# First attention: normalisation of x moved to ScalarE, its copies of transposed weights regrouped, row statistics set apart

## What was changed

ScalarE normalises x, as rstd * x + shift with shift = -mean * rstd, where VectorE did it with one tensor_scalar. GpSimd forms the shift in two more small operations, and does the whole of inv_std after its four subtractions, where it stood behind the first. It adds `bo` to x for sequence `it+2`, no longer `it+3`. ScalarE copies the third and fourth groups of transposes before its first exponential; they stood between the exponentials. On VectorE the two parts of the row statistics stand apart, with the maxima between, and the statistics of the updated x follow one step later.

```diff
@@ SyncE, load_x @@
-                at_least(sp, a["ln"], it - 1)
+                at_least(sp, a["stats"], 2 * it - 2)
@@ GpSimd, inv_std @@
-                pool.tensor_tensor(rstd[:, par:par + 1], mv[:, par, 1:2], powers[:, 2:3], ALU.add).then_inc(s["rstd"], 1)
-                pool.wait_ge(s["rstd"], 2 * it + 1)
-                pool.tensor_tensor(rstd[:, par:par + 1], rstd[:, par:par + 1], powers[:, 1:2], ALU.pow
-                                   ).then_inc(s["rstd"], 1)
+                r, m = rstd[:, par:par + 1], shift0[:, par:par + 1]
+                pool.tensor_tensor(r, mv[:, par, 1:2], powers[:, 2:3], ALU.add).then_inc(s["rstd"], 1)
+                pool.tensor_tensor(m, nought[:], mv[:, par, 0:1], ALU.subtract).then_inc(s["rstd"], 1)
+                pool.wait_ge(s["rstd"], 4 * it + 1)
+                pool.tensor_tensor(r, r, powers[:, 1:2], ALU.pow).then_inc(s["rstd"], 1)
+                pool.wait_ge(s["rstd"], 4 * it + 3)
+                pool.tensor_tensor(m, m, r, ALU.mult).then_inc(s["rstd"], 1)
@@ GpSimd, attn0 @@
                 if live(it, B):
                     shift(0)
-                if live(fur, B):
-                    inv_std(fur, 1 - par, a)
-                if live(it, B):
-                    shift(1)
...
                 if live(it, B):
-                    shift(2)
-                    shift(3)
+                    for j in range(1, NB):
+                        shift(j)
                 if live(fur, B):
-                    add_bo(fur)
+                    inv_std(fur, 1 - par, a)
+                if live(far, B):
+                    add_bo(far)
@@ ScalarE @@
+            def normalise0(k, par):
+
+                act.wait_ge(a["rstd"], 4 * k + 4)
+                at_least(act, a["xcT_pe"], k - 1)
+                act.activation(xn[:, par, :], xs[:, bass.ds(k, 1), :].rearrange("l o d -> l (o d)"), ACT.Identity,
+                               bias=shift0[:, par:par + 1], scale=rstd[:, par:par + 1]).then_inc(a["ln"], 1)
...
-                if live(it, B):
-                    exponent(0)
+                if live(far, B):
+                    normalise0(far, par)
                 if live(prv, B):
                     copy_probs(2)
-                if live(it, B):
+                    copy_probs(3)
+                if live(it, B):
+                    exponent(0)
                     exponent(1)
-                if live(prv, B):
-                    copy_probs(3)
-                if live(it, B):
                     exponent(2)
@@ VectorE, attn0 @@
                 if live(it, B):
-                    add_bias(0)
+                    sum_bias(0)
+                if live(it - 3, B):
+                    stats_of(it - 3, a)
+                if live(it, B):
+                    maxima(0)
                 if live(fur, B):
                     dve.wait_ge(x0_in[npar], half * 16 + (32 + 16 * par))
                     row_stats(fur, npar, a)
                 if live(it, B):
-                    add_bias(1)
+                    sum_bias(1)
+                if live(fur, B):
+                    row_mean(fur, npar, a)
+                if live(it, B):
+                    maxima(1)
                 if live(nxt, B):
                     additive_mask(nxt, half + par, npar)
                 if live(it, B):
-                    add_bias(2)
-                if live(fur, B):
-                    normalise(fur, npar, a, "xcT_pe", (a["rstd"], 2), rstd)
-                if live(it, B):
-                    add_bias(3)
+                    for j in range(2, NB):
+                        sum_bias(j)
+                        maxima(j)
...
-                    stats_of(old, a)
```

More of the change, by code:

```diff
@@ L158, in build @@
         bias_t = w1_t[:, 0:2 * H * S].rearrange("l (p h s) -> l p h s", p=2, h=H)
-        stats = sb("stats", [128, 6])
+        stats = sb("stats", [128, 2, 6])
         mv = sb("mv", [128, 2, 2])
@@ L165, in build @@
         rstd = sb("rstd", [128, 2])
+        shift0 = sb("shift0", [128, 2])
+        nought = sb("nought", [128, 1])
         powers = sb("powers", [128, 3])
@@ L462, in _ @@
                 pool.memset(powers[:, n:n + 1], power).then_inc(powers_set, 1)
-            pool.wait_ge(powers_set, 3)
+            pool.memset(nought[:], 0.0).then_inc(powers_set, 1)
+            pool.wait_ge(powers_set, 4)
             pool.memset(work[0:S, 0:2 * H * VP], 0.0).then_inc(consts_set, 1)
@@ L519, in attn0 @@
             def attn0(it, half, par):
-                nxt, fur = it + 1, it + 3
+                nxt, far, fur = it + 1, it + 2, it + 3
                 npar = 1 - par
@@ L560, in _ @@
             pool.wait_ge(bo_set, 1)
-            add_bo(0)
             staged(pool, B, attn0, ahead=3)
@@ L1079, in attn0 @@
                              ).then_inc(a["v"], 1)
+                if live(far, B):
+                    normalise0(far, par)
+                if live(prv, B):
+                    copy_probs(2)
+                    copy_probs(3)
                 if live(it, B):
                     exponent(0)
-                if live(prv, B):
-                    copy_probs(2)
-                if live(it, B):
                     exponent(1)
-                if live(prv, B):
-                    copy_probs(3)
-                if live(it, B):
                     exponent(2)
@@ L1303, in row_stats, with row_mean @@
             def row_stats(it, par, s):
-                dve.bn_stats(stats[:], xs[:, bass.ds(it, 1), :].rearrange("l o d -> l (o d)")).then_inc(s["stats"], 1)
+                dve.bn_stats(stats[:, par, :], xs[:, bass.ds(it, 1), :].rearrange("l o d -> l (o d)")).then_inc(s["stats"], 1)
+            def row_mean(it, par, s):
                 dve.wait_ge(s["stats"], 2 * it + 1)
+                at_least(dve, s["rstd"], 4 * it - 4)
                 dve.memset(settle[:], 0.0)
[L1309 to L1317, removed]
+                dve.bn_aggr(mv[:, par, :], stats[:, par, :]).then_inc(s["stats"], 1)
             def attn0(it, half, par):
@@ L1321, in attn0, with sum_bias @@
                 npar = 1 - par
-                def add_bias(j):
+                def sum_bias(j):
                     s = sc[:, par, HB * j:HB * j + HB, :]
@@ L1330, in add_bias, with maxima @@
                                       bias_t[:, par, HB * j:HB * j + HB, :], ALU.add).then_inc(a["biased"], 1)
+                def maxima(j):
                     dve.wait_ge(a["biased"], NB * it + j + 1)
-                    dve.reduce_max(mx[:, par, HB * j:HB * j + HB], s, AX_X).then_inc(a["max"], 1)
+                    dve.reduce_max(mx[:, par, HB * j:HB * j + HB], sc[:, par, HB * j:HB * j + HB, :], AX_X
+                                   ).then_inc(a["max"], 1)
                 if live(it, B):
-                    add_bias(0)
+                    sum_bias(0)
[3 more added lines that the diff above has]
+                    maxima(0)
                 if live(fur, B):
@@ L1373, in _ @@
             row_stats(0, 0, a)
-            normalise(0, 0, a, "xcT_pe", (a["rstd"], 2), rstd)
+            row_mean(0, 0, a)
             dve.wait_ge(w_in, 32)
@@ L1408, in _ @@
             staged(dve, B, attn0, ahead=3)
+            stats_of(B - 1, a)
             scales(f, 1, a["row_stats"], True)
```

## The computation

```python
# x (32,128,128), ctx (32,120,128), bias (32,16,128,120), mask (32,1,128,120); 16 heads of 8 columns
def layernorm(x):
    m = mean(x, -1); v = var(x, -1)
    return (x - m) / sqrt(v + 1e-5)
q = layernorm(x) @ Wq + bq; k = ctx @ Wk + bk; v = ctx @ Wv + bv      # split into heads
s = einsum('bhld,bhsd->bhls', q, k) * 8**-0.5 + bias
p = softmax(where(mask == 0, -inf, s), -1)
x = x + tanh(g_xattn[0]) * (einsum('bhls,bhsd->bhld', p, v) @ Wo + bo)
# then: ternary feed-forward, second attention (heads of 64), 8 experts with top-1 routing
```

## Where the time went without the edit

| | |
|---|---|
| time, median of 3 runs | 988.97 us (982.70 to 989.96) |
| the profiled execution | 990.14 us, span 988.4 us |
| TensorE busy | 852.4 us, 86% of the span |
| VectorE busy | 736.9 us, 75% |
| ScalarE busy | 539.0 us, 55% |
| GpSimd busy | 478.3 us, 48% |
| first attention alone, 60 to 320 us: TensorE, VectorE | 221.0, 234.6 us of 260 |
| the same: ScalarE, GpSimd | 159.9, 177.5 us of 260 |

### Its profile

The page is one execution under the profiler, slowest core; times in us unless marked ns, Lnnn a source line. Parts: engine busy times, 40 slices in busy tenths (PEclk is TensorE's granted clock), DMA queues, the critical chain, the costliest instruction groups (busy, mean ns, idle before and its releaser), DMA issues.

```text
span 988.4 us, 28737 instructions
## 1 busy us (share of the span) xinstructions
PE 852.4 (86%) x8588; PEld 675.6 (68%) x8589; DVE 736.9 (75%) x1938; ACT 539.0 (55%) x1159; POOL 478.3 (48%) x753
## 2 busy tenths in 40 slices
PE   0687888888887799599999999999999997299995
PEld 0365565556565477489998989898999986156663
DVE  3698999989997577568888888888888885244442
ACT  1265666656665455267666666676666664023321
POOL 2466666676667222314354555554544554223443
PEclk9899999999999799899999999999999998589998
DMA  6455555554554200000000000000000002222221
GB/s 175 111 137 128 134 133 140 133 142 125 137 138 145 70 0 0 6 8 7 7 17 17 18 16 16 16 16 13 16 16 16 12 12 96 71 62 66 70 66 26
DMA packets 107044, 62.59 MB, mean 63 GB/s; under 512 B 77529, under 2 KB 102620, under 8 KB 106864
## 3 DMA queue, kind: packets, MB, share of 16 engines
q1 hardware_dynamic: 103488, 55.59, 22.2%
q0 software_dynamic: 2784, 6.33, 1.9%
q10 hardware_dynamic: 720, 0.00, 0.0%
HBM read 54.38 MB, written 7.97 MB: 63 GB/s over the span
## 4 chain that ended last, share of the span: by engine, by line
PE 46%; issue 22%; POOL 13%; DVE 12%; DMA 2%; ACT 2%; SPq 2%; DVEq 1%; POOLq 1%; ACTq 0%
PE bank L876 6%; PE bank L846 5%; POOL b_t L527 4%; PE bank L998 4%; PE bank L848 4%; PE bank L847 4%; PE bank L1009 3%; DVE mx L1503 3%; PE bank L822 3%; PE bank L841 3%; PE bank L781 3%; PE bank L900 3%; PE bank L790 2%; POOL rstd L500 2%; DVE b_t L1506 1%
## 5 line engine op out<-in xcount | busy, mean ns | idle before, releaser
L555 POOL TENSOR_TENSOR b_t<-b_t,rden 128x480 f32<-128x480 f32 x128 | 125.2, 991 | 205.5 <-DVE rden L1301 205.3
L527 POOL TENSOR_TENSOR b_t<-b_t,mx 128x480 f32<-128x480 f32 x128 | 126.2, 987 | 87.9 <-DVE mx L1332 87.5
L1128 ACT COPY prT<-bank 120x512 f32<-120x512 f32 x128 | 68.9, 590 | 100.7 <-PE bank L841 100.7
L1061 ACT ACTIVATE b_t<-b_t 128x480 f32<-128x480 f32 x128 | 77.6, 606 | 67.0 <-POOL b_t L527 66.7
L1506 DVE TENSOR_TENSOR b_t<-bank,mx 128x480 f32<-128x480 f32 x128 | 84.2, 658 | 12.8
L1329 DVE TENSOR_TENSOR b_t<-bank,w_t 128x480 f32<-128x480 f32 x128 | 83.4, 652 | 13.4 <-PE bank L696 13.1
L1055 ACT COPY prT<-bank 120x512 f32<-120x512 f32 x128 | 71.3, 583 | 31.5 <-PE bank L707 31.5
L846 PE MATMUL bank<-xcT_hi,w_hi 128*128 128x256 f32 (+1 forms) x256 | 80.0, 313 | 8.1 <-DVE r_lg L1535 2.9
L1332 DVE TENSOR_REDUCE mx<-b_t 128x4 f32<-128x480 f32 x128 | 83.6, 653 | 4.4
L1503 DVE TENSOR_REDUCE mx<-bank 128x4 f32<-128x480 f32 x128 | 83.1, 649 | 3.4 <-PE bank L822 3.4
L1296 DVE TENSOR_REDUCE den<-b_t 128x4 f32<-128x480 f32 x128 | 81.6, 637 | 0.5 <-ACT b_t L1134 0.5
(11 more groups left out here) (229 smaller groups left out, 2147.4 us busy)
## 6 DMA issues: line engine op xcount, KB each, us to landing
w_t<-in_fside_Bx16xSxS SPq DMA_DIRECT2D x128, 240.0 KB, 2.8
ctx_tok<-in_ctx SPq DMA_DIRECT2D x64, 60.0 KB, 2.0
work<-sorted_rows SPq DMA_DIRECT2D x39, 65.0 KB, 1.8
work<-sorted_rows SPq DMA_DIRECT2D x39, 64.0 KB, 1.8
xs<-in_x SPq DMA_DIRECT2D x32, 64.0 KB, 2.3
w_t<-in_L_ffn_W SPq DMA_DIRECT2D x1, 2048.0 KB, 8.6
b_t<-in_L_ffn_b SPq DMA_DIRECT2D x1, 2048.0 KB, 7.6
mask_i<-in_mask_Bx1xSxS_ik SPq DMA_DIRECT2D x32, 60.0 KB, 2.0
```

The source lines that it names most:

```text
L527: pool.tensor_tensor(s, s, mx[:, par, HB * j:HB * j + HB].unsqueeze(2).to_broadcast([L, HB, S]), ALU.subtract).then_inc(a["shifted"], 1)
L555: pool.tensor_tensor(p, p, rden[:, par, HB * j:HB * j + HB].unsqueeze(2).to_broadcast([L, HB, S]), ALU.mult).then_inc(s["normed"], 1)
```

## Measured

Run time went down by 2.9%.

The kernel after takes 957.57 us (957.37 to 958.29), the kernel before 986.79 us in the same session: a ratio of 0.9707, 95% interval 0.9683 to 0.9731. The profiled execution took 958.29 us, with a span of 956.5 us. Nearly all of the 31.9 us between the profiled spans came from the first attention: from the start of its first sum with the bias to that of its last, VectorE's rows span 38.29 to 311.41 us before and 40.12 to 280.17 us after. That is 33.1 us less, in a stretch that begins 1.8 us later.

A forecast was written before the change was run, and what follows sets the result against it. VectorE was taken to bound the first attention's step, with a ring through ScalarE's fourth copy close behind; steps of 7.65 us, some 0.95 us less over about 29 steps, take 27 us off 989: 962 us, between 950 and 974.

The forecast's parts named there:

- VectorE bounds the step: First attention: VectorE, busy 8.02 and 7.96 us of the 17.18 us a pair of steps takes, sets the step.
- a second ring through the fourth copy: First attention: TensorE's transposes of x wait for ScalarE's fourth copy, behind the second group's exponential, which needs VectorE and GpSimd.
- TensorE's wait of 1.14 us a step for that copy: First attention: with ScalarE's two copies ahead of all exponentials, this wait, 31.9 us over 28 steps, should mostly go.
- the normalisation's 0.71 us: First attention: taking the normalisation off VectorE saves 0.71 us a step, start to next start, of a 0.80 us operation.
- the gaps that close on VectorE: First attention: moving the statistics apart from what depends on them closes two short gaps, some 0.1 to 0.2 us.
- the 0.15 us in the sum: VectorE's new floor a step: 8.59 - 0.71 - 0.15, about 7.7 us; the 0.15 stands for the closed gaps.
- 7.65: First attention: expected step in us, some 0.95 us less, over about 29 steps.
- ScalarE's new pass: First attention: ScalarE takes over a pass the size of its copy of q, 0.36 us, and has room for it.
- The start: Kernel's start: may lose a microsecond, as the first normalisation now stands behind ScalarE's preparation.
- The feared wait for the load of x: First attention: 1.4 us in every step would make steps about 9.0 us, the whole about 1,000 us.

## Afterwards

### Why the prediction was right, and two of its terms were not

The kernel went from 986.79 to 957.57 us (ratio 0.9707, interval 0.9683 to 0.9731), where 962 us, between 950 and 974, was forecast. The main cause: in the first attention two things of nearly the same length set the step, VectorE's own work and a ring that runs from the scores through VectorE's first sum and maximum, GpSimd's work up to its second subtraction, ScalarE's second exponential and fourth copy of transposed weights, and back to TensorE's next scores. The change shortens the first and cuts the second. Run alone, ScalarE's copies ahead of its exponentials gave 7.4 us, and VectorE's statistics set apart 6.6 us; the two together gave 21.3 us (ratio 0.9778), about three quarters of the change's gain, without the normalisation leaving VectorE. The undisturbed steps show the same: 8.60 us before, 8.47 and 8.40 with one part, 8.06 with both, 7.60 with the whole change. With everything of the change but the copies put back between the exponentials, the kernel took 987.82 us, the time of before (ratio 0.999, 0.9975 to 1.0005).

Point by point:

- That VectorE bounds the step, with a second ring through the fourth copy close to it, was right. The ring alone showed 8.4 us a step with the statistics set apart, VectorE alone 8.21 and 8.73 by turns with the copies moved ahead, against 8.59 on the mean before.
- That TensorE's wait of 1.14 us a step for that copy would mostly go was right: the transposes of x now come at most 0.2 us late. What the prediction did not say is that this cut decides what the rest is worth. With the copies put back, the whole rest gained nothing, also because GpSimd's new order made the ring 0.17 us longer; the statistics set apart alone, in GpSimd's old order, had gained 6.6 us.
- The step that failed first: the normalisation's 0.71 us were taken off VectorE as a whole. Most of that row was waiting for GpSimd (the same operation takes 0.26 us to the next start where no long pass of GpSimd runs), and after the move the additive mask waited in its place: from 0.12 to 0.65 us to the next start. With the other two parts in place, the move took the narrow step from 7.80 to 7.33 us, 0.47 us net, and the kernel from 966.84 to 957.57 us.
- The step that failed second: the gaps that close on VectorE were put at 0.1 to 0.2 us. They were 0.7 us: from start to start, in a step without the loop's turn, the first two sums went from 0.70 to 0.57 us each, the statistics from 0.32 to 0.20, their aggregate from 0.18 to 0.11, the sum into x from 0.42 to 0.22, the statistics of the updated x from 0.26 to 0.20.
- The two misses cancel, which is luck: the mask took back 0.53 us, and the gaps gave 0.57 us more than the 0.15 us in the sum. VectorE's step came out at 7.40 us without the idle time at the loop's turn, and the mean step at 7.60 us, where the sum gave 7.73 and 7.65 was forecast. About 3 us more came, between the profiled executions, from two long steps of before, 11.42 and 9.91 us, in which TensorE's granted clock fell from 1.00 to as little as 0.54; the forecast did not count them. The time is right, the account of it only in part.
- ScalarE's new pass took 0.51 us, not 0.36; the kernel got its gain all the same. The start lost 1.8 us, not 1. The feared wait for the load of x came to 1.5 us in all.

That the long rows were waiting is shown from both sides. With the mask at the head of VectorE's step, beside GpSimd's operations on one column, it took 0.23 us, and the kernel 946.66 us. With the normalisation left on VectorE, but at the end of the step, it took 0.35 us instead of 1.07, and the kernel 948.78 us, below the 957.57 us of the change.

### What to carry to other kernels

Where an engine is busy nearly all of a step, look for a ring of about the same length before counting what a shorter engine brings: here each cut alone gave 7 us, both 21. Before an operation goes to another engine, look at what runs beside it on GpSimd: a small tensor_scalar whose row ended with a GpSimd pass was waiting in both cases here, another place in the same program can save more than another engine, and whatever takes its old place may wait there instead. Between two operations of VectorE where the second reads the first, put one that doesn't: that gave 0.12 to 0.13 us behind each of the first two sums and the statistics.

### What was not expected of the hardware

A wait of VectorE for GpSimd stands in the profile as the duration of the row, not as idle time: the normalisation of 128x128 has 0.35 us alone, 0.80 us in the order of before and 1.07 us where it starts with GpSimd's pass, and the mask 0.23 or 0.73 us, all counted as busy. VectorE's busy share was therefore partly a share of waiting.

A dependent follower on VectorE starts later than an independent one: 0.70 against 0.57 us behind a sum over 480 columns, 0.32 against 0.20 us behind the statistics of 128.

In the loop of two steps a turn, every second step is about 0.5 us longer where VectorE sets it (7.33 and 7.84 us after, 8.21 and 8.73 with the copies alone), with 0.44 us idle once a turn; where the ring sets it, the two are alike (8.38 and 8.42, 8.55 and 8.59 us). The last step of the loop, behind which no further turn comes, lacks it: 7.39 us after, 8.27 with the copies alone. So the idle time belongs to the loop's turn; why, no run shows, as none was made without the loop.
